# A transformer layer on one core: TensorE multiplies constants 16 times before its first real work

**Trace summary.** One profiled execution on the slowest core, in us unless ns is written; L12 is line 12 of the kernel. 1 busy time (PEld: TensorE's weight loads), 2 busy tenths in 40 slices (PEclk: granted clock), 3 DMA queues, 4 the chain that ended last, 5 costly groups with the idle time before them and its releaser, 6 DMA issues.

```text
span 815.3 us, 12425 instructions
## 1 busy us (share of the span) xinstructions
PE 734.1 (90%) x4368; PEld 274.9 (34%) x4368; DVE 528.6 (65%) x1257; ACT 564.8 (69%) x584; POOL 161.2 (20%) x163
## 2 busy tenths in 40 slices
PE   1778999999999999899999998999999899986675
PEld 1342322334234233253443232344342233433233
DVE  6664643777426698778536788785045763846996
ACT  0136777887976788688767887897978999860322
POOL 5032040315112401240115203100102143011110
PEclk9989899999999999899999999999999999998556
DMA  3047059578662634538382707247546162010000
GB/s 110 0 136 125 4 173 194 150 111 186 142 107 43 112 51 76 103 94 160 107 150 63 122 15 114 73 99 165 103 103 97 35 129 54 16 66 0 1 26 27
DMA packets 31245, 74.26 MB, mean 91 GB/s; under 512 B 12160, under 2 KB 13888, under 8 KB 30792
## 3 DMA queue, kind: packets, MB, share of 16 engines
q1 hardware_dynamic: 27016, 63.94, 39.2%
q0 software_dynamic: 3072, 8.39, 4.0%
q10 hardware_dynamic: 1088, 1.05, 0.5%
HBM read 47.43 MB, written 21.74 MB: 85 GB/s over the span
## 4 chain that ended last, share of the span: by engine, by line
PE 70%; DVE 14%; ACT 10%; issue 3%; POOL 2%; DMA 1%; DVEq 0%; POOLq 0%
PE o_ps L620 24%; PE s_ps L681 18%; ACT probs L758 9%; PE m_ps L525 7%; PE m_ps L534 4%; PE m_ps L604 3%; PE m_ps L566 3%; DVE hid L1368 3%; PE m_ps L589 2%; PE m_ps L597 1%; DVE sg L1323 1%; PE m_ps L518 1%; DVE xn L1229 1%; POOL xn L937 1%; DMA xn<-in_L_tok_projection,idx 1%
## 5 line engine op out<-in xcount | busy, mean ns | idle before, releaser
L758 ACT ACTIVATE probs<-s_ps 128x1024 f32<-128x1024 f32 x512 | 493.0, 1023 | 132.8 <-PE s_ps L681 131.0
L620 PE MATMUL o_ps<-probs,vs 128*32 128x512 f32 x2048 | 276.2, 612 | 0.6 <-ACT probs L758 0.6
L681 PE MATMUL s_ps<-qh,kh 64*128 64x512 f32 x1024 | 210.1, 468 | 12.4 <-ACT probs L758 8.2
L681 PEld LDWEIGHTS s_ps<-qh,kh 64*128 64x128 f32 x1024 | 86.3, 186 | 163.3 <-ACT probs L758 132.6
L525 PE MATMUL m_ps<-xT,wqkv 128*128 128x512 f32 x128 | 70.3, 655 | 1.4 <-ACT xT L722 1.4
L620 PEld LDWEIGHTS o_ps<-probs,vs 128*32 128x32 f32 x2048 | 40.4, 108 | 82.0 <-issue 80.4
L1368 DVE SCALAR_TENSOR_TENSOR hid<-m_ps,sx,b_row 128x512 f32<-128x512 f32 x64 | 45.5, 747 | 21.4 <-PE m_ps L589 20.3
L1184 DVE TENSOR_SCALAR qk<-m_ps,bqk 128x512 f32<-128x512 f32 x30 | 22.4, 748 | 48.7 <-PE m_ps L525 48.7
L998 POOL TENSOR_TENSOR h<-h,b_row 128x256 f32<-128x256 f32 x32 | 25.2, 793 | 143.7 <-DVE xq L1328 141.2
L1016 POOL TENSOR_TENSOR attn<-attn,a_div 128x1024 f32<-128x1024 f32 (+1 forms) x8 | 19.0, 2378 | 130.0 <-DMA a_div<-inv_dram 130.0
L589 PE MATMUL m_ps<-w1T,xqT 128*128 128x512 bf16 x128 | 41.1, 444 | 2.7 <-DVE xqT L1358 1.0
(11 more groups left out here) (162 smaller groups left out, 745.9 us busy)
## 6 DMA issues: line engine op xcount, KB each, us to landing
parts_dram<-work SPq DMA_DIRECT2D x32, 512.0 KB
qh<-parts_dram SPq DMA_DIRECT2D x90, 128.0 KB
kh<-parts_dram SPq DMA_DIRECT2D x30, 256.0 KB
kh<-parts_dram SPq DMA_DIRECT2D x30, 128.0 KB
attn<-o_sb SPq DMA_DIRECT2D x60, 64.0 KB
a_div<-inv_dram SPq DMA_DIRECT2D x60, 64.0 KB, 2.2
kh<-parts_dram SPq DMA_DIRECT2D x30, 112.0 KB
qh<-parts_dram SPq DMA_DIRECT2D x30, 112.0 KB
```

The costliest lines, as they stand in the source:

```text
L620: last = nc.tensor.matmul(o_ps[32 * hh:32 * hh + 32, og % 2, :], vs[og // HALVES % 2][:, j, hh, :], probs[:, s % 2, hh, :], start=(j == 0) ...
L681: last = nc.tensor.matmul(s_ps[:, n % 2, a, :], kh[g % 2][r, p, j * P:(j + 1) * P], qh[g % 2][r, p, half * HALF:(half + 1) * HALF], start= ...
L758: nc.scalar.activation(probs[:, s % 2, 2 * p:2 * p + 2, :], s_ps[:, n % 2, :, :], ACT.Exp).then_inc(exp_done, 1)
```

**Timings so far.**

- time, median of 3 runs (lowest to highest): 811.4 us (810.82 to 814.76)
- time of the profiled execution: 817.02 us
- its span: 815.3 us
- TensorE busy: 734.1 us, 90% of the span
- ScalarE busy: 564.8 us, 69%
- VectorE busy: 528.6 us, 65%
- GpSimd busy: 161.2 us, 20%
- mean granted TensorE clock: 0.949
- first product on TensorE: at 16.60 us
- first attention product: at 57.04 us

**Task.**

```python
h = jnp.take(projection, idx, axis=0)                  # (4, 1024, 256) float32
h = h + attn(_layernorm(h), W_qkv, b_qkv, W_proj, b_proj)
h = h + ffn(_layernorm(h), W1, b1, W2, b2)

def attn(x, ...):                                      # per batch row and head
    q, k, v = split(x @ W_qkv + b_qkv)
    denom = fro_norm(q) * max_column_sum(abs(x))
    sim = -(q_row_2 - 2.0 * q @ k.T + k_col_2) / denom # q_row_2, k_col_2: one number a head
    return (softmax(sim) @ v) @ W_proj + b_proj

def ffn(x, ...):                                       # two linear layers, gelu between
    bitlinear(x, W, b) = quantised(x) @ ternary(W).T + b
```

**Patch.** TensorE's setup waits for the constants first, then for the first four gathers. It then multiplies `ones` by `ident` 16 times, into the first 128 columns of each bank of `o_ps` in turn, and waits for the weights after that. Nobody reads the products.

```diff
@@ -434,8 +434,12 @@
         @block.tensor
         def _(pe):
             def setup():
+                pe.wait_ge(const_step, CONSTANTS)
+
+                pe.wait_ge(head_in[0], 16 * 4)
+                for n in range(16):
+                    nc.tensor.matmul(o_ps[:, n % 2, 0:P], ones[:], ident[:], start=True, stop=True)
                 pe.wait_ge(w_in, 16 * 4)
-                pe.wait_ge(const_step, CONSTANTS)
 
             def turn(t):
 
```

**Estimate beforehand.** The prediction took a ladder to bound the kernel: tokens land, VectorE normalises half, TensorE transposes and projects, VectorE normalises the rest. A lead of 1.2 us off 811.4 us gave 810.2 us, range 807.5 to 812.8.

**After the run.** New time over old: 0.9972, so close to no change.

| | before | after |
|---|---|---|
| time, median of 20 runs each (lowest to highest) | 812.83 us (810.82 to 816.04) | 811.11 us (808.71 to 814.69) |
| ratio to before, 95% interval | | 0.9972 (0.9959 to 0.9984) |
| time of the profiled execution | 817.02 us | 810.94 us |
| its span | 815.3 us | 809.1 us |
| TensorE busy | 734.1 us | 730.5 us |

The kernel is faster by 0.28%, or (1 - 0.9972) x 812.83 = 2.3 us, with 1.3 to 3.3 us by the interval; the two medians are 1.7 us apart. The spans of the two profiled executions are 6.2 us apart, far more than the medians are.

A forecast was written before the change was run, and what follows sets the result against it.

The forecast's parts named there:

- a little faster, less than half a per cent: Whole kernel: 810.2 us forecast; chances 0.06 faster by over 0.5%, 0.91 within 0.5%, 0.03 slower by over 0.5%.
- a warm engine for the first projections: First transposes and projections on TensorE: 1.2 us instead of 1.94, and 3.7 us instead of 6.57.
- When the constants end: Added multiplications on TensorE, from about 10.4 us: end near 17.3 us if the engine speeds up, 18.2 us if all slow.
- How late the real work comes: TensorE's first real products, at 16.60 us before: 0.7 us late if the engine speeds up, 1.6 us if all slow.
- the lead: Second transposes on TensorE: start at 23.6 to 24.8 us instead of 25.2, gaining 0.4 to 1.7 us; 1.2 reaches the end.
- Behind it the ladder is as before: Work behind the second transposes: unchanged, so the lead of 1.2 us of 811.4 reaches the end.
- The way to the other side: First real products: constants stay slow, a short wait lowers the clock, products late and slow by 1.6 us: 813.0 us.

**Why the prediction was right, and where its sum was off.**

**The main cause.** TensorE's first real products met an engine at its upper clock instead of its lower one, so that the second half of the tokens could be transposed and projected 2.45 us earlier. The first eight passes of the projections, 512 columns each, took 3.67 us with the 16 added multiplications (the constants) and 6.57 us before. With the constants left out and the waits left as changed they took 6.74 us, and the kernel took 814.53 us against 814.81 us, a ratio of 1.0002 (0.9983 to 1.0021). With the constants it was 0.9972 (0.9959 to 0.9984), 2.3 us of 812.83 us. The Trainium skill, "TensorE: Matmul & The Clock Gate", Part 1, says that a clock gate lets through half of the 2.4 GHz pulses while the engine is idle and all of them once it is busy. The traces agree: 6.57 us against 3.67 us for the same passes, whose weight loads came 0.85 us apart in the slow stretch (at 23.66 and 24.51 us, before) and 0.43 us apart in the fast stretch (at 28.99 and 29.42 us), and granted clocks near 0.5 in the slow stretches behind 30 us and 1.00 between them.

**The forecast of "a little faster, less than half a per cent" held.** 810.2 us was forecast, within 807.5 to 812.8, with 0.91 on a change of less than 0.5%; 811.11 us was measured. The reason was right too: a warm engine for the first projections, of which VectorE's work on the second half of the tokens takes back a part. That the number came within 0.9 us is in part luck. The gain was forecast as 1.2 us and measured as 2.3 us by the ratio, or 1.7 us by the medians; and it was taken off 811.4 us, the median of three runs before, while 20 runs gave 812.83 us. The two misses have opposite signs.

**When the constants end: right, by terms that were not.** They were to end at 17.3 us if the clock rises during them; the trace has 17.31 us. The terms given for it (a start at 10.4 us, 5 us at 0.24 us a pass, the rest of the 32 passes at 0.15 us) add up to 17.1 us. The start was 10.80 us. A slow pass was rightly priced: with 8 multiplications instead of 16, all of them slow, it took 234 ns. A fast one took 103 ns (34 passes in 3.50 us, with 32 multiplications). The 6.51 us of the 32 passes are then, by an estimate from these two, 24 to 25 passes at the slow price, about 5.7 us, and 7 to 8 at the fast price, about 0.8 us.

**How late the real work comes: less than forecast.** 0.7 to 1.6 us was forecast; the first transposes started 0.55 us late (17.15 us for 16.60). VectorE's copy behind them came 0.07 us late (17.79 us for 17.72), because the faster transposes made the rest good. This is why the second half of the tokens was ready at about the same time as before.

**The term that was mis-sized: the lead.** The lead is how much earlier the work on the second half of the tokens starts. The prediction took it from where the next transposes start, 23.6 to 24.8 us for 25.2, which it called 0.4 to 1.7 us (by these figures 0.4 to 1.6), with 1.2 in the sum. They started at 23.66 us, as early as it allowed; but before, their products are in the trace at 25.66 us, and only a weight load for them is near 25.2 us (25.24). The projections behind them had been held by something else again: the last four transposes waited until VectorE had read the first q out of its bank, and that read came 2.45 us earlier (23.42 us for 25.87). So the second projections started at 25.60 us instead of 28.05, a lead of 2.45 us. The first ones had ended 3.25 us earlier (22.58 us for 25.83); the other 0.8 us was lost where VectorE, still normalising, read the q late.

**That this lead reaches the end: shown by timed runs, within their noise.** With 32 multiplications instead of 16 the engine was as warm (3.67 us for the first eight passes), but everything started 3.6 us later, the second projections at 29.16 us. The kernel took 1.0015 of the time before (0.9993 to 1.0037) instead of 0.9972: 3.5 us of time for 3.56 us of place. The lead of 2.45 us stands beside a measured gain of 2.3 us. With intervals of 1 us and more on either side of each ratio, that the figures meet so closely is luck; that they go together is not. The other three kernels fit too, though their intervals all hold no change: second projections 0.14 us later than before, 0.12 us earlier and 0.98 us earlier, with ratios of 1.0002, 1.0005 and 0.9989. In the traces with 16 and with 32 multiplications the low clocks also fall at the same points of the work (from about 34 and 54 us, and from about 37 and 58 us), and there the lag of 3.6 us is still 3.63 us at the softmax tiles of 94.79 and 98.42 us.

**"Behind it the ladder is as before": true to about 35 us, and then not in any one execution.** The ladder is the chain of normalising, transposing and projecting ahead of the attention. Some 7 us behind the start of the second projections, the products of `x_diag` still stood 2.45 us apart, as those did (33.03 us for 35.48). Behind them the clock dips where TensorE has had little to do: before, it was busy 2.21 of the 4.70 us and 1.63 of the 4.20 us ahead of two dips of about 7 us near 43 and 80 us; after, 1.77 of 3.80 us and 0.89 of 4.30 us ahead of two of about 3.5 us near 34 and 54 us. Before, TensorE also waited 2.66 us for VectorE's normalised tokens of the next sequence, just ahead of the dip near 80 us. The two profiled executions are therefore 7.24 us apart at about 100 us, and their spans 6.2 us at the end, against 2.3 us by the timed runs. That such a drift needs no change of the work is shown by the kernel with the constants left out: its second projections started at 28.19 us, 0.14 us behind before, and the softmax tiles of 102.03 us came at 99.14 us, while its time was that of before. With 8 multiplications instead of 16 the second projections started 2.1 us ahead of those with 32 (27.07 us for 29.16), and the same softmax tiles came at 98.42 us in both traces. How much the change itself moves the dips and that wait on average is open, and a part of the 2.3 us can be theirs.

**The way to the other side did not come up.** Slow constants followed by a wait that lets the clock fall was to cost 1.6 us. The 16 multiplications sped up before they ended, and no wait followed them. TensorE did wait 1.07 us for VectorE before the second transposes, and the eight passes behind it still took 3.67 us. With 8 multiplications the constants did stay slow, the real work started on time, and five of the first eight passes were slow again.

**What to carry to other kernels.**

Work that warms TensorE has to end where the real work begins: 16 multiplications up to that point won 2.3 us, the same 16 ending 7.7 us ahead of it nothing (ratio 1.0005), and 16 more than needed cost 3.5 us. Look for a stretch at the start where equal passes take nearly twice what they take later, and count as gain only what the next wait behind it leaves: here the first projections ended 3.25 us earlier and the second ones started 2.45 us earlier. A gain of 0.3% is read from the starts of the same instructions ahead of the first dip of the clock and from many timed runs, not from the ends of two profiled executions, whose spans differed by 6.2 us here.

**What the runs showed of the hardware that was not expected.**

The column of the granted clock could not be read at the start of these traces. Windows of before, with the first eight passes of the projections above and the second eight below:

```profile
19.30:25.60 6.30, 6.30 (x8) 2.59 (x9) 2.36 (x11) 0.69 (x1) 1.28 (x2) 1.00 0.00 0
28.00:31.60 3.60, 3.55 (x9) 1.66 (x10) 2.78 (x4) 0.69 (x1) 0.00 (x0) 1.00 0.01 2
```

Both read 1.00, though the passes take 821 ns (6.57 us over eight) in the first and 459 ns (3.67 over eight) in the second. Where the engine had been busy early, with the constants moved to 2.84 us, the same slow projections were recorded at 0.52. At the start of these traces the length of equal passes tells the clock, and the column does not.

Constants that kept the engine busy to 8.99 us did not keep its clock: it was 0.50 at 11.50 us, 2.5 us later. A wait of 1.07 us, before the second transposes of the kernel with 16 multiplications, did not bring it down: the eight passes behind it took 3.67 us.
